# The second pass's transposes: eight on TensorE, or sixteen blocks of 32 partitions on VectorE

### Which function is being tuned?

```python
x = x + attn(cond(x, cond_512, ...), ...)        # pass 1: conv chain, then a causal convolution (s4)
x = x + ffn(cond2(x, cond_512, ...), ...)        # pass 2: conv chain, then:

def ffn(x, W_base, b_base, W_router, A, B):      # T = 64*64 rows of 1024
    base = xf @ W_base.T + b_base
    logits = xf @ W_router.T
    rw, sel = top_k(logits, 2); rw = softmax(rw)
    w = einsum('tk,tke->te', rw, onehot(sel))
    h = einsum('td,erd->ter', xf, A)
    return base + einsum('ter,te,eor->to', h, w, B) * 2.0
```

### Which lines change?

For the tiles 33 to 62 (`by_blocks`), VectorE transposes `v3` into `ps_x` in sixteen instructions. Each turns eight 32x32 blocks: 32 partitions by 2 x 4 x 32 elements. They stand in three parts in VectorE's queue (4, 6 and 6), around and between the parts of the router and the low-rank product. TensorE no longer has the eight transposes, and the first half of its third FFN product stands ahead of the wait for the router. ScalarE sets the row ends before `composed2`, and waits for the low-rank product of the tile before, ahead of `u_h`. The first tile and the last of the pass keep TensorE's transposes.

```diff
@@ -631,6 +631,10 @@
     def edges(i, stage):
 
         return [e for e, t in EDGE_TURN.items() if i == t + stage]
+    def by_blocks(g):
+        return here(g) and TILES < g < LAST
 
     def first(g):
         return here(g) and place(g)[0] == 0
@@ -1062,6 +1066,9 @@
 
             def turned(g):
                 act.wait_ge(tr_done, at(g))
+                if by_blocks(g):
+                    act.wait_ge(pe_out, place(g)[1])
                 A(u_h[:, :, :, :].rearrange("m k b c -> m b k c"), ps_x[:, :, :].rearrange("m b (k c) -> m b k c", c=C), ACT.Copy)\
                     .then_inc(u_hi, 1)
 
@@ -1131,10 +1138,13 @@
                     A(bt_h, xo[:, :], ACT.Copy, scale=LORA).then_inc(bt_hi, 1)
                 if here(i + 1):
                     layer0(i + 1)
+                if by_blocks(i):
+                    row_ends(i)
+                if here(i + 1):
                     composed2(i + 1)
                     column_sums(i + 1)
                     pads(i + 1)
-                if here(i):
+                if here(i) and not by_blocks(i):
                     row_ends(i)
                 if second(i - 1):
                     _, t = place(i - 1)
@@ -1448,6 +1458,19 @@
                                 ps_x[:, :, :].rearrange("m b (k c) -> m b k c", c=C),
                                 u_h[:, :, :, :].rearrange("m k b c -> m b k c").bitcast(F32), ALU.subtract).then_inc(u_lo, 1)
 
+            def turn(g, n0, n1):
+                if n0 == 0:
+                    ve.wait_ge(v3_fix, at(g))
+                    ve.wait_ge(a_lo, at(g + 1, 2, 1))
+                    ve.wait_ge(as_sum, at(g + 1))
+                for n in range(n0, n1):
+                    frm, to = slice(32 * (n % 4), 32 * (n % 4) + 32), slice(32 * (n // 4), 32 * (n // 4) + 32)
+                    ins = V.transpose(ps_x[to, :, :].rearrange("p b (k n) -> p b k n", n=P)[:, :, :, frm],
+                                      v3[frm, :, :].rearrange("p b (k n) -> p b k n", n=P)[:, :, :, to])
+                if n1 == 16:
+                    ins.then_inc(tr_done, 1)
             def even_and_odd(g):
                 V.tensor_tensor(s_sum.rearrange("m j b c -> m b j c"),
                                 ps_x[:, :, :].rearrange("m b (j q c) -> m b j q c", q=2, c=C)[:, :, 0:3, 1, :],
@@ -1466,8 +1489,7 @@
                 ve.wait_ge(s4_done, at(g))
                 V.tensor_tensor(xr[:, :, :], ps_q[:, :, :], xr[:, :, :], ALU.add).then_inc(x1_ready, 1)
 
-            def router(k):
-
+            def router_begin(k):
                 g = GATE * k
                 ve.wait_ge(pe_gate, k + 1)
                 V.tensor_copy(logit[:, :], ps_p[:, ER:ER + E]).then_inc(gate_step, 1)
@@ -1477,6 +1499,9 @@
                 ve.wait_ge(gate_step, g + 2)
                 V.memset(topf[:, :], 0.0)
                 V.max_index(topi[:, :], top[:, :], logit[:, :]).then_inc(gate_step, 1)
+            def router_end(k):
+                g = GATE * k
                 V.tensor_tensor(gate[:, 0:1], top[:, 1:2], top[:, 0:1], ALU.subtract).then_inc(gate_step, 1)
                 ve.wait_ge(gate_step, g + 3)
                 V.tensor_copy(topf[:, :], topi[:, :]).then_inc(gate_step, 1)
@@ -1617,8 +1642,15 @@
                 if not second(i - 1):
 
                     inserted(i)
+                if by_blocks(i):
+                    turn(i, 0, 4)
                 if second(i - 1):
-                    router(place(i - 1)[1])
+                    router_begin(place(i - 1)[1])
+                if by_blocks(i):
+                    turn(i, 4, 10)
+                if second(i - 1):
+                    router_end(place(i - 1)[1])
                 if here(i + 1):
                     composed2(i + 1)
                 if first(i - 1):
@@ -1627,6 +1659,9 @@
                     composed1(i + 2)
                 if second(i - 1):
                     lora(place(i - 1)[1])
+                if by_blocks(i):
+                    turn(i, 10, 16)
+                if second(i - 1):
                     output(place(i - 1)[1])
 
             first_turns()
@@ -1907,6 +1942,9 @@
                     step1(i + 2)
                 if second(i - 1):
                     _, t = place(i - 1)
+                    if by_blocks(i):
+                        edges_read(i)
+                        ffn(2, range(KT // 2))
                     pe.wait_ge(hw_ready, t + 1)
                     if here(i):
                         pe.wait_ge(pair_out, at(i, 2, 1))
@@ -1927,15 +1965,14 @@
                         for n in range(len(sums)):
                             lora(n).then_inc(pe_out, 1)
                     else:
-                        edges_read(i)
-                        ffn(2)
+                        ffn(2, range(KT // 2, KT))
                         pe.wait_ge(hwT_lo, t + 1)
                         if turn_is(i, TILES + 1):
                             pe.wait_ge(bt_lo, 1)
                         for n in range(len(sums)):
                             ins = lora(n)
                         ins.then_inc(pe_out, 1)
-                if here(i):
+                if here(i) and not by_blocks(i):
                     if here(i + 1):
                         pe.wait_ge(a_lo, at(i + 1, 2, 1))
                         pe.wait_ge(as_sum, at(i + 1))
```

### Where does the old version spend its time?

The page is one execution under the profiler, slowest core; times in us unless marked ns, Lnnn a source line. Parts: engine busy times, 40 slices in busy tenths (PEclk is TensorE's granted clock), DMA queues, the critical chain, the costliest instruction groups (busy, mean ns, idle before and its releaser), DMA issues.

```text
span 1392.4 us, 23407 instructions
## 1 busy us (share of the span) xinstructions
PE 1342.5 (96%) x8559; PEld 1271.5 (91%) x8559; DVE 922.8 (66%) x2133; ACT 822.1 (59%) x1649; POOL 796.2 (57%) x598
## 2 busy tenths in 40 slices
PE   3799999999999999999999999999999999999998
PEld 3588898998899998899999999999999999999998
DVE  7877777778777777775665756655556555555653
ACT  4587777777778887774544445545455454545530
POOL 5367875666666776675455554555545455454542
PEclk9899999999999999999999999999999999999999
DMA  3234444444445554452544324334243432424322
GB/s 127 82 103 127 128 127 127 128 132 130 137 139 148 141 131 127 127 148 75 142 84 122 100 75 126 97 103 119 74 133 89 118 105 83 139 74 126 97 84 82
DMA packets 85988, 158.64 MB, mean 114 GB/s; under 512 B 26473, under 2 KB 47858, under 8 KB 85746
## 3 DMA queue, kind: packets, MB, share of 16 engines
q1 hardware_dynamic: 84610, 155.18, 40.0%
q10 hardware_dynamic: 1264, 1.96, 0.4%
HBM read 94.18 MB, written 33.56 MB: 92 GB/s over the span
## 4 chain that ended last, share of the span: by engine, by line
PE 81%; DVE 8%; POOL 4%; ACT 4%; issue 2%; DMA 1%; SPq 0%; ACTq 0%; DVEq 0%; POOLq 0%
PE psum L1643 26%; PE psum L1645 25%; PE psum L1644 25%; PE psum L1751 3%; DMA vm_f<-vv 1%; DVE vv L1421 1%; DVE xr L1463 1%; POOL xs_l L865 1%; DVE vm_l L1427 1%; POOL vbuf L844 1%; POOL vbuf L840 1%; DVE xr L1467 0%; DVE a_f L1438 0%; PE psum L271 0%; POOL xe L236 0%
## 5 line engine op out<-in xcount | busy, mean ns | idle before, releaser
L840 POOL TENSOR_TENSOR vbuf<-vbuf 128x512 f32<-128x512 f32 x64 | 98.5, 1539 | 302.3 <-ACT vbuf L1060 302.3
L1643 PE MATMUL psum<-wt_h,u_h 128*128 128x386 f32 (+1 forms) x760 | 260.9, 343 | 0.0
L1645 PE MATMUL psum<-wt_h,u_l 128*128 128x386 f32 (+1 forms) x760 | 258.1, 340 | 0.0
L1644 PE MATMUL psum<-wt_l,u_h 128*128 128x386 f32 (+1 forms) x760 | 257.6, 339 | 0.0
L1433 DVE SCALAR_TENSOR_TENSOR a_l<-psum,tabs,a_h 128x512 fp32r<-128x512 f32 x128 | 95.7, 751 | 163.1 <-ACT a_h L1028 163.0
L854 POOL TENSOR_TENSOR vm_f<-vm_f 128x512 f32<-128x512 f32 x64 | 82.6, 1291 | 171.3 <-DVE vm_l L1427 171.1
L1053 ACT ACTIVATE vbuf<-psum,tabs 128x512 f32<-128x512 f32 x128 | 105.3, 823 | 87.4 <-PE psum L1645 87.3
L1643 PE MATMUL psum<-a_h,vm_h 128*128 128x256 f32 x512 | 152.6, 298 | 4.2 <-ACT vbuf L1053 4.2
L1065 ACT ACTIVATE u_h<-psum 128x1024 fp32r<-128x1024 f32 x64 | 65.6, 1025 | 144.8 <-PE psum L1751 144.6
L865 POOL TENSOR_TENSOR xs_l<-xin,xs_h 128x1024 fp32r<-128x1024 f32 x64 | 141.9, 2218 | 14.8 <-ACT xs_h L1014 14.8
L1421 DVE SCALAR_TENSOR_TENSOR vv<-psum,vv 128x192 f32<-128x192 f32 (+2 forms) x384 | 137.3, 357 | 13.2
(11 more groups left out here) (306 smaller groups left out, 4022.2 us busy)
## 6 DMA issues: line engine op xcount, KB each, us to landing
vm_f<-vv SPq DMA_DIRECT2D x256, 112.0 KB, 2.7
xin<-in_x_ph_dram SPq DMA_DIRECT2D x32, 512.0 KB, 4.4
xr<-in_x_row_dram SPq DMA_DIRECT2D x32, 512.0 KB, 5.1
x1d<-xr SPq DMA_DIRECT2D x64, 256.0 KB, 3.3
xin<-x1d SPq DMA_DIRECT2D x32, 512.0 KB, 5.1
xr<-x1d SPq DMA_DIRECT2D x64, 256.0 KB, 5.7
xo<-in_b_base_dram SPq DMA_DIRECT2D x32, 512.0 KB, 3.9
out_dram<-xo SPq DMA_DIRECT2D x31, 512.0 KB, 3.0
```

Of the source, the lines that this page charges most:

```text
L840: G.tensor_tensor(v3[:, :, 1:H:2], v3[:, :, 1:H:2], by_odd, ALU.subtract).then_inc(v3_odd, 1)
L1643: nc.tensor.matmul(to, stat_h, mov_h, start=first_ and n == 0, stop=False, skip_group_check=True)
L1644: nc.tensor.matmul(to, stat_h, mov_l, start=False, stop=False, skip_group_check=True)
L1645: ins = nc.tensor.matmul(to, stat_l, mov_h, start=False, stop=end, skip_group_check=True)
```

### How long did it take before?

| | |
|---|---|
| time, median of 3 (lowest, highest) | 1393.0 us (1391.82, 1396.42) |
| profiled execution: its own time, its span | 1394.25 us, 1392.4 us |
| granted TensorE clock, mean | 0.995 of full |
| busy share: TensorE, VectorE, ScalarE, GpSimd | 96%, 66%, 59%, 57% |
| chain that ended last, by engine | TensorE 81%, VectorE 8%, GpSimd 4%, ScalarE 4% |
| one turn of the second pass (start of its transposes, 934.26 and 958.85) | 24.59 us |

### What was predicted before the run?

TensorE was taken to bound the kernel where the change acts; 30 turns x 0.79 us = 24 us, nearly all kept, so 1393 - 24 = 1369 us, between 1364 and 1387; faster 0.83, within 0.3% 0.05, slower 0.12.

### What happened to the run time?

The kernel now needs 1.7% less time.

| | before | after |
|---|---|---|
| time, median | 1393.2 us (4 runs, 1391.82 to 1396.42) | 1369.17 us (4 runs, 1368.1 to 1371.1) |
| ratio to before, 95% interval | | 0.9826 [0.9806, 0.9846] |
| profiled execution, span | 1392.4 us | 1367.2 us |
| granted TensorE clock, mean | 0.995 | 0.995 |
| busy share: TensorE, VectorE, ScalarE, GpSimd | 96%, 66%, 59%, 57% | 96%, 80%, 60%, 58% |

A forecast was written before the change was run, and what follows sets the result against it.

The forecast's parts named there:

- What TensorE gives up: TensorE's queue, end of a turn: eight transposes cost 0.79 us between starts; over 30 turns 24 us leave.
- What a block costs: VectorE: each of sixteen 32-partition by 256-element transposes estimated at 0.36 to 0.43 us, 6 to 7 us a turn.
- The rival way: VectorE: fp32 transposes into PSUM take 0.65 us or more, u_l comes late, run about 1420 us; slower had chance 0.12.
- VectorE's holes: VectorE: 4.06 us idle before the output's addition, and a 2.21 us subtraction waiting behind GpSimd, give the blocks room.
- The split of the FFN product: TensorE: half the third FFN product ahead of the router wait gives the router about 2 us more.
- The room left behind the last block: After VectorE's last six blocks: u_l still has over 2 us before layer 0 of the next tile needs the banks.

### Why was the prediction right?

The measured outcome, 24 us faster, has one main cause: eight transposes a turn left the queue of TensorE, the engine that was busy for all 580 us between 760 and 1340 us. With everything of the change but the move itself (TensorE still transposing) the kernel took 1392.05 us, 0.2% under the kernel before beside it; with the move it took 1369.17 us. An ordinary turn took 24.59 us before, 24.63 us with the new order alone and 23.73 us with the move. The forecast of 1369 us has its mechanism right; that the number fits to 1 us is in part luck, as below.

- **What TensorE gives up: right.** The prediction priced the transposes by the distance of starts around them, 0.79 us a turn, not by their 1.04 us of duration, and multiplied by 30 turns. The distance went from 0.97 to 0.18 us, as forecast. Two terms that the sum of 24 us left out cancel, and that is luck. The product behind the transposes is 0.08 us shorter as well, so a turn gained 0.86 us, and 30 such turns would make 26 us. In the four turns where VectorE also has the edge columns' work, TensorE now waits 1.9 us in all, and they gained 0.5 us together instead of 3.4 us. With fifteen of the sixteen blocks left out, just these four turns were 2.9 us shorter, the ordinary ones were unchanged, and the kernel took 1366.2 us: the blocks cost about 3 us.
- **What a block costs: a little low.** It was put at 0.36 to 0.43 us, after an operation of 256 elements; measured 0.456 us, 7.5 us a turn rather than 6 to 7. The rival way, a block of 0.65 us or more that makes the kernel slower, did not come true.
- **VectorE's holes: right.** The prediction said that a 128x1 subtraction lasted 2.21 us because it waited behind GpSimd's long addition, and that 4.06 us ahead of the output's addition were idle. The trace before shows the first: the addition ends at 950.96 us and the subtraction at 950.98 us. With six blocks ahead of the subtraction it takes 0.16 us. The last six blocks fill the idle time and end at 949.70 us, 0.33 us after the low-rank product's last matmul.
- **The split of the FFN product: right, and worth more than said.** Half of the third FFN product went ahead of TensorE's wait for the router, and the prediction named it as 2 us of help. With the product left whole behind the wait, TensorE stood still 1.09 us a turn and the kernel took 1414.09 us, slower than before the change. The move is only a gain with the split.
- **The room left behind the last block: wrong, without harm.** The prediction took as the limit that layer 0 of the next tile waits for `u_l`, the part of the turned tile that VectorE forms last, and gave it over 2 us. That slack is real (`u_l` ends at 952.22, layer 0 starts at 954.86 us), but a nearer limit was overlooked: ScalarE's queue holds `u_h`, its rounding of the turned tile, and then the evacuation of the next tile's first pair out of PSUM, on which TensorE's second pair waits. There 0.29 us were left. Four more blocks of VectorE work in each of 20 turns (1.8 us a turn) cost 28 us, and TensorE's 1.07 us of waiting each turn stood at that evacuation; with the evacuation put ahead of `u_h`, 13 of the 28 us came back. Of the 15 us that stayed, 8 (0.40 us in each of the 20 turns) fit the delay that the four blocks still give the evacuation; the rest is open. So 1369 us was reached with 0.3 us of margin a turn, not 2, and that it sufficed is luck. The slower side was nearer than the rival's price of 0.65 us a block said: 0.29 us over the last six blocks is 0.05 us each, so by this estimate a block of little more than 0.50 us would have begun to cost.

By the Trainium skill, page "VectorE: DVE Perf Modes", section "Rules for kernel authors", a 128x128 transpose belongs on TensorE where PSUM will do as its target. The traces agree that TensorE is the cheaper place, and differ on what is better for this kernel: the same tile takes 0.79 us of TensorE's queue and 7.5 us of VectorE's, and moving it made the kernel faster, since TensorE had none of that 0.79 us to spare.

### What carries over to other kernels?

Where one engine is busy without a gap, moving work off it can pay even at nine times the price, as here, as long as the other engine's idle stretches lie where the data are ready; price the gain by the distance between starts around the work, and multiply by the turns. Then follow what the moved work releases through every queue it passes: the engine that comes next holds its operations in order, and the tightest wait may be for the second thing in that queue, not for the moved result itself. What hides the longer chain (here half a product ahead of a wait) has to go in with the move; without it the same move made the kernel 20 us slower than before.

### What did the runs show of the hardware that was not expected?

- VectorE's fp32 transpose of 32 partitions by 256 elements takes 0.456 us on average into PSUM (four in a row 1.83 us) and 0.433 us into SBUF (four in a row 1.78 us, each within its own 32 partitions): the target hardly matters. By the Trainium skill, page "Vector Engine (DVE) Microarchitecture Reference", section "3.8 The reshape front-end and per-opcode configuration", the transposing front end sustains one element per cycle and lane; the runs give only an upper bound on the time of one element, 0.456 / 256 = 1.8 ns with all fixed costs in it, as none of them varied the length.
- When a two-input VectorE operation from SBUF meets GpSimd's 2.67 us addition, it waits for its end: in the kernel before, each of the 26 subtractions that start during the addition ends 0.01 to 0.03 us after it, and of the six others five take 0.14 us and one 0.41 us. The 128x1 subtraction had a median of 1.51 us before and of 0.16 us after, where it stands behind six blocks.
- The transposes, which read one input from SBUF, aren't held up in this way: in the changed kernel six of them beside GpSimd's addition took 2.80 us (939.77 us), and six while GpSimd stood still took 2.79 us (795.00 us). All 384 between 760 and 1340 us lie between 0.447 and 0.467 us.
